# A vision transformer block: query, key and value taken from the pixels by merged matrices, biases by two-row products

### What is the reference?

```python
# x: 16 images of 512x512; 16x16 patches, 1024 tokens of 256 values, and a class token per image
h = patches(x + pos_emb) @ dense_w + dense_b            # tokenizer
h = concat([cls_tok, h], axis=1)
# layer 0
a = layernorm(h)
q, k, v = rope(a @ W_Q), rope(a @ W_K), a @ W_V
h = h + ((q @ k.T) * decay_mask) @ v                    # GAMMA ** (n - m) for n >= m
t = layernorm(h)
p = softmax(t @ router_w.T); top 2 of 8 experts, weights made to sum to 1
h = h + sum over the two: weight * (gelu(t @ w1[e] + b1[e]) @ w2[e] + b2[e])
```

### What was edited?

Query, key and value no longer come from the transposed, normalised rows but from the pixels: ahead of the turns the centred dense matrix is multiplied with the weights once, and the turns use the products. The positions are added to the pixels themselves, by GpSimd, ahead of the split. The transposes of the rows and their split go. The bias of the rows and of the values enters by a product of a two-row constant (ones) with a two-row pair (high and low half of the bias), at the head of each sum in PSUM. The bias of query and key is added in the rotating passes, which take it as a scalar per partition and so become eight passes of 512 columns. ScalarE copies the projected rows out. The pixels' halves have two buffers each.

```diff
@@ buffers
-        x_hi = sb("pixels_hi", [P, KC, W], F32R)
-        x_lo = sb("pixels_lo", [P, KC, W], F32R)
+        x_hi, x_lo = [None, None], [None, None]
+        x_hi[0] = sb("pixels_hi0", [P, KC, W], F32R)
...
-        a_hi = sb("a_hi", [P, KC, W], F32R)
-        a_lo = sb("a_lo", [P, KC, W], F32R)
+        x_hi[1] = sb("pixels_hi1", [P, KC, W], F32R)
+        x_lo[1] = sb("pixels_lo1", [P, KC, W], F32R)
@@ TensorE, project (values alike, with bias_pair)
-                    x = [lambda k, half=half: half[:, k, c * P:(c + 1) * P] for half in (x_hi, x_lo)]
+                    x = [lambda k, half=half: half[:, k, c * P:(c + 1) * P] for half in (x_hi[j], x_lo[j])]
                     w = [lambda k, half=half: half[:, k, :] for half in (dense_hi, dense_lo)]
-                    mm = split_product(own_bank(pair[0], pair[2], c), x, w, True)
+                    dst = own_bank(pair[0], pair[2], c)
+                    pe.matmul(dst, ones_row[0:2, :], token_pair[0:2, :], start=True, stop=False)
+                    mm = split_product(dst, x, w, True, begin=False)
@@ TensorE, features
-                x = (lambda k: a_hi[:, k, :]), (lambda k: a_lo[:, k, :])
+                x = (lambda k: x_hi[j][:, k, :]), (lambda k: x_lo[j][:, k, :])
...
-                    pe.wait_ge(a_hi_done, 2 * both(i, j))
@@ TensorE, ahead of the turns
+            def merge(dst, weight):
+                for k in range(KC):
+                    for j in range(KC):
+                        mm = pe.matmul(dst(k), dense_t[:, j, k * P:(k + 1) * P], weight(j), start=(j == 0),
+                                       stop=(j == KC - 1))
+                mm.then_inc(merged_mm, 1)
+            merge(lambda k: pair[1][:, k, :], lambda j: query_key(qkv_sb)[:, :, j, :])
...
+            merge(lambda k: pair[3][:, k, 0:DX], lambda j: value(qkv_sb)[:, j, :])
...
-            position(1, (pair[0], pair[2]))
@@ TensorE, the turn
                 if lives(i, j, 0):
                     scores(i, j)
-                if lives(i, j, 1):
-                    transpose_a(image(i, j, 1), parity(j, 1))
                 if lives(i, j, 0):
                     state_steps(i, j)
@@ ScalarE
             def high_x(i, j):
-                act.wait_ge(x_loaded, 16 * own(i, j))
-                wait(act, h0_mm, 2 * own(i, j, -1))
-                wait(act, x_lo_done, own(i, j, -1))
-                act.activation(x_hi[:, :, :], x_sb[:, :, :], ACT.Copy).then_inc(x_hi_done, 1)
+                act.wait_ge(x_summed, own(i, j))
+                wait(act, q_mm, 2 * own(i, j, -2))
+                act.activation(x_hi[j][:, :, :], x_sb[:, :, :], ACT.Copy).then_inc(x_hi_done, 1)
+
+            def take_h0(i, j):
+                wait(act, h1_done, 2 * both(i, j, -2))
+                for m, buf in enumerate((pair[0], pair[2])):
+                    act.wait_ge(h0_mm, 2 * own(i, j, -1) + m + 1)
+                    act.activation(h0[:, j, 2 * m:2 * m + 2, :], buf[:, :, 0:DX], ACT.Copy).then_inc(h0_done, 1)
@@ ScalarE, the turn
+                if lives(i, j, 1):
+                    take_h0(image(i, j, 1), parity(j, 1))
                 if lives(i, j, 0):
                     copy_kt(i, j)
-                if lives(i, j, 1):
-                    split_a(image(i, j, 1), parity(j, 1))
@@ VectorE, rotate
                 for dst, table in ((by_cos, tables), (by_sin, tables + 1)):
-                    ins = dve.tensor_tensor(dst[:, m, :, :], src[:, :, :],
-                                            rope_sb[:, table, j:j + 1, :].to_broadcast([P, 2, W]), ALU.mult)
+                    for f in range(KC):
+                        ins = dve.scalar_tensor_tensor(dst[:, m, f, :], src[:, f, :], qk_bias[:, 1 - m, f:f + 1],
+                                                       rope_sb[:, table, j, :], ALU.add, ALU.mult)
@@ VectorE, the turn
-                if lives(i, j, 1):
-                    add_position(image(i, j, 1), parity(j, 1))
...
-                if lives(i, j, 1):
-                    low_a(image(i, j, 1), parity(j, 1))
@@ GpSimd
+            def add_position(i, j):
+                pool.wait_ge(x_loaded, 16 * own(i, j))
+                pool.tensor_tensor(x_sb[:, :, :], x_sb[:, :, :], pos_sb[:, :, j * W:(j + 1) * W], ALU.add)\
+                    .then_inc(x_summed, 1)
@@ GpSimd, the turn
                 if lives(i, j, -2):
                     scatter(image(i, j, -2), j)
+                if lives(i, j, 2):
+                    add_position(image(i, j, 2), j)
                 if lives(i, j, 1):
                     inverse_deviation(0, TILES, both(i, j, 0), first_rstd[:, parity(j, 1), :])
```

More of the change, by code:

```diff
@@ L268, in phase1 @@
         s0 = sb("s0", [P, 1])
+        dense_c, bias_c = by_cos[:, 0, :, D:2 * D], by_cos[:, 1, :, D:D + P]
+        a0_t = by_sin[:, 1, 1, 0:D].rearrange("p (k n) -> p k n", k=KC)
+        sums = sb("sums", [P, KC + 1])
+        qk_bias = sb("qk_bias", [P, 2, KC])
+        bias_hi = sb("bias_hi", [P, DX], F32R)
+        bias_pair = sb("bias_pair", [P, DX], F32R)
+        ones_row = sb("ones_row", [P, P], F32R)
+        token_hi = sb("token_hi", [P, DX], F32R)
+        token_pair = sb("token_pair", [P, DX], F32R)
         early_loaded, loaded = sem("early_loaded"), sem("loaded")
@@ L274, in phase1 @@
         half_set = sem("half_set")
-        mean_set, mean_mm, centred = sem("mean_set"), sem("mean_mm"), sem("centred")
+        mean_set, sums_done, centred = sem("mean_set"), sem("sums_done"), sem("centred")
+        x_summed, merged_mm, ones_set = sem("x_summed"), sem("merged_mm"), sem("ones_set")
+        bias_mm, bias_split = sem("bias_mm"), sem("bias_split")
+        token_hi_done, token_lo_done, token_split = sem("token_hi_done"), sem("token_lo_done"), sem("token_split")
         qkv_split = sem("qkv_split")
@@ L288, in phase1 @@
         cls_normed, normed = sem("cls_normed"), sem("normed")
-        at_mm, a_hi_done, a_lo_done = sem("at_mm"), sem("a_hi_done"), sem("a_lo_done")
+        at_mm, cls_turned = sem("at_mm"), sem("cls_turned")
         q_mm, k_mm, v_mm = sem("q_mm"), sem("k_mm"), sem("v_mm")
@@ L454, in tensor, with split_product @@
         def tensor(pe, experts):
-            def split_product(dst, x, w, x_stationary, low_ready=None):
+            def split_product(dst, x, w, x_stationary, begin=True):
                 passes = [(k, 0, b) for k in range(KC) for b in (1, 0)] + [(k, 1, 0) for k in range(KC)]
                 for n, (k, a, b) in enumerate(passes):
-                    if a == 1 and k == 0 and low_ready:
-                        low_ready()
                     lhs, rhs = (x[a](k), w[b](k)) if x_stationary else (w[b](k), x[a](k))
-                    mm = pe.matmul(dst, lhs, rhs, start=(n == 0), stop=(n == len(passes) - 1))
+                    mm = pe.matmul(dst, lhs, rhs, start=(begin and n == 0), stop=(n == len(passes) - 1))
                 return mm
@@ L522, in features @@
                          for half in (qkv_hi, qkv_lo)]
-                    low_ready = (lambda: pe.wait_ge(a_lo_done, 2 * both(i, j))) if m == 1 and f == 0 else None
-                    split_product(dst[:, f, :], x, w, False, low_ready).then_inc(done, 1)
+                    split_product(dst[:, f, :], x, w, False).then_inc(done, 1)
             def values(i, j):
@@ L529, in values @@
                 for c in range(TILES):
-                    x = [lambda k, half=half: half[:, k, c * P:(c + 1) * P] for half in (a_hi, a_lo)]
+                    x = [lambda k, half=half: half[:, k, c * P:(c + 1) * P] for half in (x_hi[j], x_lo[j])]
                     w = [lambda k, half=half: value(half)[:, k, :] for half in (qkv_hi, qkv_lo)]
-                    mm = split_product(own_bank(pair[2], pair[3], c), x, w, True)
+                    dst = own_bank(pair[2], pair[3], c)
+                    pe.matmul(dst, ones_row[0:2, :], bias_pair[0:2, :], start=True, stop=False)
+                    mm = split_product(dst, x, w, True, begin=False)
                     if c % 2:
@@ L622, in tensor @@
             mm.then_inc(router_mm, 1)
+            pe.wait_ge(centred, 1)
             for j in range(KC):
                 for k in range(KC):
-                    mm = pe.transpose(pair[3][:, 0, j * D + k * P:j * D + (k + 1) * P],
-                                      dense_sb[:, k, j * P:(j + 1) * P], ident_sb[:, :])
+                    mm = pe.transpose(pair[3][:, 0, j * D + k * P:j * D + (k + 1) * P], dense_c[:, k, j * P:(j + 1) * P],
+                                      ident_sb[:, :])
             mm.then_inc(turned_mm, 1)
@@ L636, in tensor @@
             pe.wait_ge(router_centred, 1)
+            for k in range(KC):
+                pe.matmul(pair[3][:, 1, KC * E:(KC + 1) * E], bias_cols_sb[:, k, :], router_c[:, k, :],
+                          start=(k == 0), stop=(k == KC - 1))
             pe.wait_ge(turned_done, 1)
[L638 to L641, removed]
@@ L642, in tensor @@
-            mm.then_inc(ext_mm, 1)
-            pe.wait_ge(weights_loaded, 3 * 16)
```

(171 more changed lines are left out.)

29 lines of the change are left out of this document (5 added, 24 removed).

### What does the profiler show before the change?

One profiled execution on the slowest core, in us unless ns is written; L12 is line 12 of the kernel. 1 busy time (PEld: TensorE's weight loads), 2 busy tenths in 40 slices (PEclk: granted clock), 3 DMA queues, 4 the chain that ended last, 5 costly groups with the idle time before them and its releaser, 6 DMA issues. The chain is left out here.

```text
span 1381.2 us, 33034 instructions
## 1 busy us (share of the span) xinstructions
PE 1295.1 (94%) x8946; PEld 1188.9 (86%) x8947; DVE 1184.9 (86%) x3453; ACT 641.1 (46%) x1275; POOL 806.0 (58%) x811
## 2 busy tenths in 40 slices
PE   7799999999999999999999996889999989999995
PEld 6688888888888888888888886889999989999994
DVE  3589999998999989989999898988888878888885
ACT  2122323213223232132231325768877778888882
POOL 1235666656656667566665664655555546665565
PEclk9899999999999999999999999999999999999998
DMA  8501221211212112112121125889999878778872
GB/s 299 180 32 48 73 71 55 88 47 64 79 47 80 63 60 83 47 72 71 52 87 52 63 78 193 282 292 324 334 322 320 297 242 253 249 236 245 246 242 97
DMA packets 84857, 209.34 MB, mean 152 GB/s; under 512 B 15872, under 2 KB 25376, under 8 KB 84256
## 3 DMA queue, kind: packets, MB, share of 16 engines
q1 hardware_dynamic: 58624, 135.20, 31.0%
q0 software_dynamic: 26176, 73.47, 14.1%
HBM read 97.42 MB, written 84.90 MB: 132 GB/s over the span
## 5 line engine op out<-in xcount | busy, mean ns | idle before, releaser
L1407 POOL DMA_INDIRECT records<-rec,place_of x256 | 267.3, 1044 | 130.0 <-issue 67.9
L1646 PE MATMUL pair<-x_hi,w_sb 128*128 128x256 f32 x1152 | 227.7, 290 | 9.3 <-DMA w_sb<-every 8.4
L1667 PE MATMUL pair<-every,g_hi 128*128 x1152 | 223.3, 287 | 9.0 <-DVE raw L1796 6.0
L785 ACT ACTIVATE kt_sb<-pair,key_scale 128x256 f32<-128x256 f32 x128 | 50.1, 474 | 377.0 <-PE pair L551 377.0
L1839 POOL DMA_INDIRECT partial<-raw,row_of x144 | 142.3, 988 | 110.0 <-DVE raw L1796 74.2
L1646 PEld LDWEIGHTS pair<-x_hi,w_sb 128*128 128x128 f32 x1152 | 186.9, 194 | 12.1 <-DMA w_sb<-every 5.4
L1839 POOL DMA_INDIRECT out<-raw,row_of x144 | 144.2, 1002 | 90.2 <-DVE raw L1796 46.0
L1667 PEld LDWEIGHTS pair<-every,g_hi 128*128 128x128 f32 x1152 | 186.9, 194 | 11.2 <-issue 11.0
L1667 PE MATMUL pair<-every,g_lo 128*128 x576 | 164.4, 285 | 0.0
L1646 PE MATMUL pair<-x_lo,w_sb 128*128 128x256 f32 x576 | 164.2, 285 | 0.0
L1709 ACT ACTIVATE pair<-pair,b_sb 128x256 f32<-128x256 f32 x288 | 118.7, 448 | 60.8 <-PE pair L1646 38.4
(11 more groups left out here) (205 smaller groups left out, 3262.6 us busy)
## 6 DMA issues: line engine op xcount, KB each, us to landing
x_in<-records SPq DMA_DIRECT2D x144, 272.0 KB
w_sb<-every SPq DMA_DIRECT2D x72, 512.0 KB
raw<-partial SPq DMA_DIRECT2D x72, 256.0 KB
x_sb<-x_fm SPq DMA_DIRECT2D x32, 512.0 KB, 3.6
records<-rec,place_of POOLq DMA_INDIRECT x258, 2.4
raw<-w SPq DMA_DIRECT2D x16, 256.0 KB, 5.0
records<-pads SPq DMA_DIRECT2D x2, 1904.0 KB
records<-pads SPq DMA_DIRECT2D x14, 272.0 KB
```

Source lines behind the costliest of these rows:

```text
L1407: pool.indirect_dma_start(records, bass.IndirectOffsetOnAxis(ap=place_of[:, j, n, c:c + 1], axis=0), rec[:, j, c, :], None).then_inc(scatt ...
L1646: mm = pe.matmul(hidden(j)[:, f, rows], w[:, h, k, f * P:(f + 1) * P], x[:, o, k, rows], start=(n == 0), stop=(n == 3 * KC - 1))
L1667: mm = pe.matmul(dst, x[:, o, k, c * P:(c + 1) * P], w, start=(n == 0), stop=(n == 3 * KC - 1))
```

### What were the times without the change?

| | |
|---|---|
| median of 3 runs | 1384.72 us (1381.55 to 1387.57) |
| the profiled execution | 1383.03 us, span 1381.2 us |
| busy over the span: PE, DVE, POOL, ACT | 94%, 86%, 58%, 46% |
| busy in 300 to 600 us: PE, DVE, POOL, ACT | 290.6, 274.1, 191.6, 82.7 us |
| granted TensorE clock in 300 to 600 us | 1.00 |
| in 400 to 800 us, 16 turns: L502, transposes of the rows (PE) | x128, 16.6 us busy |
| the same: L889, position added (DVE) | x32, 685 ns each |
| the same: L914, low half of the transposed rows (DVE) | x32, 682 ns each |
| the same: L924, the four rotating passes (DVE), 1024 columns | x64, 1221 and 1213 ns each |
| the same: L463, fp32r products of 264 columns with 128 rows | x128 in 33.7 us busy |
| the same: PE waits at L463 for DVE by_sin L924 | 12.9 us, 16 times |

### What was predicted before the run?

VectorE and TensorE bound the turn before; a new ring through GpSimd's sum then sets it at 31.7 us. 28 turns x 7.0 = 196 us more, less about 5 for the start: 1,578 us predicted, range 1,530 to 1,640.

### Faster or slower?

New time over old: 1.183, so slower.

The changed kernel took 1636.87 us (median of 4 runs, 1629.62 to 1650.33) against 1384.88 before (median of 4): 1.183 times as long, 95% interval 1.175 to 1.191. The profiled execution took 1650.33 us (1383.03 before).

A forecast was written before the change was run, and what follows sets the result against it.

The forecast's parts named there:

- The main cause: GpSimd's position sum behind eight scatters, then ScalarE's high half, VectorE's low half: a new link, turn 7.0 us longer.
- The terms of the ring: Two stretches of a turn: 14.8 us from places to next split, about 16.9 from split to places.
- From the places to the next split: 0.8 us to the first scatter, 10.2 for eight, 2.5 sum, 1.1 high half, 0.2 signals: 14.8, against 7.7 before.
- From the split to the places: VectorE splits, rotates, routes, rotates again, TensorE projects and ranks: 17.0 us before, still about 16.9.
- the forecast ring of 31.7 us: Places, scatters, sum, high half, low half and back to places: near 31.7 us a turn, 7.0 more.
- the clock: Longer pauses of TensorE may lower its granted clock, so the range leans upwards; no time given.
- Its count of 28 turns: The ring holds in about 28 of 32 turns, 28 x 7.0 = 196 us.
- its turn before: Steady turn of 512 tokens before the change, from one VectorE pixel split to the next: 24.7 us.
- TensorE's side comes out even: TensorE loses eight transposes a turn and gains eight two-row products, about as much.
- the case on the other side: Sum ready before VectorE's split: only TensorE's 0.72 us over 31 turns and shorter start remain, about 1,360 us; faster: chance 0.05.
- The start: The stretch before the steady turns gets shorter, taking about 5 us off the total.

### Why the forecast of a much slower kernel was right, and where its sum was off

The forecast was 1,578 us, between 1,530 and 1,640; measured were 1,637 (1,630 to 1,650), against 1,385 before: inside the range, but near its upper end, and one of the four executions lay beyond it.

**The main cause, forecast, is shown.** The change put the sum of pixels and positions behind the eight scatters in GpSimd's order, and made ScalarE's high half and VectorE's low half, its first work of a turn, wait for it. The scatters in turn wait for the places (the row of each token's record in the lists by expert) that VectorE writes late in its own turn, after its split, two rotations and a projection by TensorE. That closes a ring over four engines, none of which is full: VectorE's share of busy time fell from 86% to 68%. The turn grew from 25.1 to 33.1 us. With nothing changed but the sum, moved ahead of the scatters behind the rotation of the queries, the kernel took 1,479 us instead of 1,637: 158 of the 252 us. The 158 us hold the lower clock that came with the ring: granted were 0.92 of full speed between 400 and 800 us, and 1.00 again with the sum moved ahead of the scatters.

**The terms of the ring.** From the places to the next split the forecast had 14.8 us; the turns show 14.4. From the split to the places it had 16.9; a turn whose projection ran at full clock shows 17.5. That these are so near is in part luck: TensorE's projection took 4.84 us instead of 3.02, dearer than the forecast had it, and VectorE's routing steps between its rotations took 4.4 us instead of 5.4 (the mask of hits 0.23 in place of 1.19), a gain that it had not named. So the forecast ring of 31.7 us is such a turn (31.9). But only 8 turns are of this kind. In 20 the projection took 6.3 to 8.0 us: TensorE, which now stands still for 1.5 to 3 us at a time, did part of it at the lower clock. The forecast had named the clock as the reason for which the range leaned upwards, but put no time on it. Its count of 28 turns was right: the 28 turns from the fourth split on took 33.7 us each, 2.0 more than the forecast ring, which makes 57 us. Two small slips are in the forecast's numbers: its sum comes to 1,576 us and not 1,577, and its turn before, 24.7 us, was the shorter of two that alternate (24.7 and 25.3).

**The step that missed: TensorE's side comes out even.** The forecast set eight two-row products of a turn against eight transposes, as about equal; the eight transposes had taken 0.87 us. A two-row product costs 0.51 us: a tile of the projection takes 1.24 us with it and 0.73 without. A product of the same columns over all 128 rows costs 0.12, so the dear part is that the rows go from 128 to 2 and back, not that there is a product more. That is 4.1 us a turn for TensorE instead of about 0.9. In the ring the four of the projection count, 1.8 us at full clock; and with the ring undone, leaving the products out of the sums took the kernel from 1,479 to 1,366 us, 113 us. In the changed kernel, with its ring, leaving them out took off 95 us: the projection then took 3.0 to 3.1 us in each turn of the ring, and hardly any of it ran at the lower clock.

**So the case on the other side was wrong in its time.** The forecast said that with the sum ready in time the kernel would take about 1,360 us. With the sum ready in time it took 1,479; only with the two-row products left out as well did it come to 1,366. Without the products the rest of the change is thus a gain, but of about 20 us (1,366 against 1,387 before on the same chip); no run splits these 20 us further. Part of what the transposes gave back is lost too: they had filled the time in which ScalarE copies the keys, and without them TensorE waits 0.56 us a turn for that copy.

**The start.** The forecast took it to be 5 us shorter. The first low half starts 6.4 us later (24.5 instead of 18.1 us), so the sign was wrong; on the sum it is a small term.

What stays open: in one turn of the changed kernel's trace the second scatter followed the first after 3.3 us instead of 1.4, and no run was made for it; what the lower clock alone costs was not separated from the ring; and the 128-row products were not timed with the sum behind the second rotation.

### What carries over to other kernels?

When work moves to an idle engine, its place in that engine's order decides, not the idle share: ask what stands ahead of it, what that waits for, and who waits for the moved work; if this comes round to the start, add up the ring in the trace's durations and compare it with the turn. Price a product of few rows by the gap that it leaves between the weight loads on either side, and give a constant product all 128 rows if the full rows around it are to stay close together. A long sum on GpSimd should be put where VectorE has no small steps on SBUF that others wait for.

### What did the runs show that was not expected?

- A two-row product of 264 columns between products of 128 rows cost 0.51 us, the same columns with 128 rows 0.12 us.
- A routing step of VectorE on 64 columns, 0.22 us alone, took 2.27 us while GpSimd ran a sum of 1024 columns (2.36 us), and ended 0.09 us after it; with the sum in that place and the two-row products left out, the kernel took 1,449 us, with the sum behind the second rotation 1,366.
- In most turns, after waits of 1.5 to 3.0 us, TensorE ran for some microseconds at 1.2 GHz, with products 0.42 us long instead of 0.28; a projection with its four bias products took 6.95 us instead of 4.84.
